# A shared expert with its weights stationary, and a new order of work on every engine

**Trace summary.** How to read it: one execution, slowest core, us unless ns; L and a number is a source line. 1 busy time by engine, 2 the same in 40 slices (tenths; PEclk the granted TensorE clock), 3 DMA queues, 4 the chain that set the end, 5 groups by cost and what they waited for, 6 DMA issues and landing times.

```text
span 437.0 us, 4860 instructions
## 1 busy us (share of the span) xinstructions
PE 395.8 (91%) x1250; PEld 190.4 (44%) x1250; DVE 186.8 (43%) x711; ACT 184.1 (42%) x385; POOL 130.9 (30%) x122
## 2 busy tenths in 40 slices
PE   4907699999979999999999999999999999999980
PEld 2402354444445553455445444444544444444430
DVE  3899788589877668765162101111100111111000
ACT  2576369362556286263423333333333333323320
POOL 1110000010162153202223244444444443444221
PEclk9965989999989999999999999999999999999996
DMA  7999460144874085405716455555555555555332
GB/s 239 355 387 387 171 205 1 24 120 113 267 180 66 8 220 134 82 4 128 160 24 92 75 91 95 96 97 94 94 96 96 97 98 97 97 90 85 64 40 38
DMA packets 30466, 53.67 MB, mean 123 GB/s; under 512 B 4774, under 2 KB 8102, under 8 KB 30438
## 3 DMA queue, kind: packets, MB, share of 16 engines
q0 software_dynamic: 11040, 24.81, 33.1%
q1 hardware_dynamic: 19398, 28.53, 18.9%
HBM read 29.93 MB, written 23.40 MB: 122 GB/s over the span
## 4 chain that ended last, share of the span: by engine, by line
PE 80%; DVE 7%; DMA 6%; ACT 2%; issue 1%; SPq 1%; POOL 0%; POOLq 0%; ACTq 0%
PE gate_up L992 40%; PE down L1013 20%; PE turned_x L972 4%; PE front L903 3%; PE turned_h L1000 3%; PE front L917 2%; DMA out_dram<-y_sb,idx 2%; PE front L909 2%; DMA w_gu<-in_ctx_dram 2%; DVE ge_words L1313 1%; PE front L901 1%; DMA x_rows<-payl 1%; DMA xg<-x_rows,idx 1%; PE turned_h L886 1%; PE turned_x L917 1%
## 5 line engine op out<-in xcount | busy, mean ns | idle before, releaser
L992 PE MATMUL gate_up<-w_gu,xT 128*128 x312 | 141.0, 595 | 0.0
L491 POOL DMA_INDIRECT out_dram<-y_sb,idx x39 | 61.9, 1587 | 120.5 <-ACT y_sb L661 63.1
L1550 DVE SCALAR_TENSOR_TENSOR h<-gate_up,p_t,silu 128x256 f32<-128x256 f32 x39 | 18.9, 484 | 164.2 <-ACT silu L634 159.1
L992 PEld LDWEIGHTS gate_up<-w_gu,xT 128*128 128x128 f32 x312 | 56.9, 192 | 58.2 <-issue 58.2
L1013 PE MATMUL down<-w_dn,hT 128*128 x156 | 73.9, 596 | 0.9 <-ACT hT L643 0.9
L992 PE MATMUL gate_up<-w_shgu,xT 128*128 128x512 f32 x128 | 58.5, 600 | 0.0
L661 ACT ACTIVATE y_sb<-down,gates 128x512 f32<-128x512 f32 x55 | 37.7, 687 | 46.1 <-PE down L1013 38.5
L634 ACT ACTIVATE silu<-gate_up,p_t 128x256 f32<-128x256 f32 x39 | 18.5, 474 | 86.6 <-PE gate_up L992 86.6
L475 POOL DMA_INDIRECT xg<-x_rows,idx x39 | 39.7, 1019 | 34.6 <-DMA x_rows<-payl 18.1
L1013 PEld LDWEIGHTS down<-w_dn,hT 128*128 128x128 f32 x156 | 27.0, 190 | 24.4 <-issue 24.4
L992 PEld LDWEIGHTS gate_up<-w_shgu,xT 128*128 128x128 f32 x128 | 23.8, 193 | 25.8 <-issue 25.6
(11 more groups left out here) (175 smaller groups left out, 415.3 us busy)
## 6 DMA issues: line engine op xcount, KB each, us to landing
w_gu<-in_L_ffn_gate_up_w_dram SPq DMA_DIRECT2D x8, 1024.0 KB, 12.5
xs<-in_x_dram SPq DMA_DIRECT2D x4, 1024.0 KB, 7.7
w_dn<-in_L_ffn_down_w_dram SPq DMA_DIRECT2D x8, 512.0 KB, 12.7
out_dram<-xs SPq DMA_DIRECT2D x4, 1024.0 KB, 7.5
x_rows<-x SPq DMA_DIRECT2D x4, 1024.0 KB, 4.8
out_dram<-y_sb POOLq DMA_DIRECT2D x16, 256.0 KB, 4.1
w_gu<-in_ctx_dram SPq DMA_DIRECT2D x4, 256.0 KB, 8.2
xg<-x_rows,idx POOLq DMA_INDIRECT x39, 4.2
```

Source lines behind the costliest of these rows:

```text
L491: G.indirect_dma_start(out=out[0:2 * N, :] if t < EARLY else out[:, :], out_offset=bass.IndirectOffsetOnAxis(ap=idx[:, t:t + 1], axis=0), ...
L992: mm = TE.matmul(g_b[j % 2][:, :], xT[:, x_slot(j), c], w, start=(c == 0), stop=(c == DC - 1))
L1550: V.scalar_tensor_tensor(h[:, :], g_b[j % 2][:, I:F2], p_t[:, t % XG:t % XG + 1], silu[:, :], ALU.mult, ALU.mult).then_inc(h_ready, 1)
```

**Starting point.**

| | before |
|---|---|
| time, median of 3 runs | 440.01 us (438.99 to 441.61) |
| the profiled execution's own time | 438.85 us |
| its span in the trace | 437.0 us |
| TensorE (PE) busy | 395.8 us (91%) |
| TensorE weight loads (PEld) busy | 190.4 us (44%) |
| VectorE (DVE) busy | 186.8 us (43%) |
| ScalarE (ACT) busy | 184.1 us (42%) |
| GpSimd (POOL) busy | 130.9 us (30%) |
| mean granted TensorE clock | 0.961 |

**Reference program.**

```python
sim = einsum('bhnd,bhmd->bnm', Q, K) / (sqrt(d) * H)
A = sigmoid(sim) * (sim >= top_k(sim, 153)[..., -1:])
A = (A + swapaxes(A, -1, -2)) * 0.5
x = x + tanh(g_xattn) * ((1 - gamma) * layernorm(x) + gamma * A)
z = layernorm(x)                                   # rows of 512
shared = silu(z @ shared_gate_w) * (z @ shared_up_w) @ shared_down_w
top_val, top_idx = top_k(z @ router_w, 2)          # 8 experts
probs[t, top_idx] = sigmoid(top_val)
gate, up = split((probs.T[:, :, None] * z) @ gate_up_w)   # per expert, 512 -> 256 + 256
expert_out = (silu(gate) * up) @ down_w
x = x + tanh(g_ffn) * (shared + expert_out.sum(0))
```

**Change tried.** The S jobs swap operands: a 128x128 block of the weights is stationary and the 128 tokens move, so that gate and up come out turned, features on partitions. VectorE then writes the product straight into `hT`, and `turn_h` and `turned_h` remain for M jobs only. The stores of rows, payload and base get one semaphore per batch. All six lists of calls (SyncE's transfers, GpSimd, ScalarE, TensorE, VectorE) are rearranged; the pieces below are those around the first batches.

```diff
@@ TensorE: up, turn_h, down
-                for c in range(DC):
-                    if kind == "S":
-                        w = w_shgu[:, c, :]
-                    else:
-                        w = w_gu[:, bass.ds(experts[n] * (DC * F2) + c * F2, F2)]
-                    mm = TE.matmul(g_b[j % 2][:, :], xT[:, x_slot(j), c], w, start=(c == 0), stop=(c == DC - 1))
+                if kind == "S":
+                    for f in range(F2 // P):
+                        for c in range(DC):
+                            mm = TE.matmul(g_b[j % 2][:, f * P:(f + 1) * P], w_shgu[:, c, f * P:(f + 1) * P],
+                                           xT[:, x_slot(j), c], start=(c == 0), stop=(c == DC - 1))
+                else:
+                    for c in range(DC):
+                        mm = TE.matmul(g_b[j % 2][:, :], xT[:, x_slot(j), c],
+                                       w_gu[:, bass.ds(experts[n] * (DC * F2) + c * F2, F2)], start=(c == 0),
+                                       stop=(c == DC - 1))
                 mm.then_inc(gu_ps, 1)
...
             def down(j):
                 kind, n = JOBS[j]
-                pe.wait_ge(ht_done, j + 1)
+                if kind == "S":
+                    pe.wait_ge(h_ready, j + 1)
+                else:
+                    pe.wait_ge(ht_done, m_count(j) + 1)
@@ VectorE: gate
                 else:
-                    V.tensor_tensor(h[:, :], g_b[j % 2][:, I:F2], silu[:, :], ALU.mult).then_inc(h_ready, 1)
+                    if j >= 2:
+                        dve.wait_ge(y_ps, j - 1)
+                    V.tensor_tensor(hT[:, j % 2].rearrange("p c t -> p (c t)"), g_b[j % 2][:, I:F2], silu[:, :],
+                                    ALU.mult).then_inc(h_ready, 1)
@@ SyncE: order of transfers
+            load_scalars()
             load_ctx(0)
             load_wqk()
-            load_scalars()
...
             load_gu(5)
+            load_gu(6)
             store_base(0)
-            load_gu(6)
             store_rows(0)
             store_rows(1)
-            load_gu(7)
-            load_x(2)
-            store_base(1)
             store_payload(0)
             store_payload(1)
+            store_base(1)
+            load_x(2)
+            load_gu(7)
             load_x(3)
@@ VectorE: order, first two batches
-            sim_stats(1)
             move(0, 3)
...
             check_search(0)
+            sim_stats(1)
             mask_sim(0)
+            first_probe(1)
             count(1, 0)
             move(1, 0)
+            add_adjacency(0)
+            row_affine(1)
+            normal_in(0)
             count(1, 1)
             move(1, 1)
-            add_adjacency(0)
-            normal_in(0)
...
             sum_pairs(0)
+            weigh_experts(1)
             rank_tokens(1)
             gate(4)
...
-            weigh_experts(0)
             count(2, 2)
-            place_columns(0)
-            weigh_experts(1)
@@ TensorE: order, from the first shared jobs
             turn_x2(0, 1)
-            pe.wait_ge(sim_ready, 11)
             up(0)
+            up(1)
...
-            turn_h(0)
-            sim_tile(3, 0)
-            up(2)
             pe.wait_ge(x2t_done, 4)
             check_search(1)
-            turn_h(1)
+            pe.wait_ge(sim_ready, 14)
+            route(0)
+            up(2)
             down(0)
```

More of the change, by code:

```diff
@@ L299, in flamingo_gated_block @@
         scattered = sem("scattered")
-        rows_out = sem("rows_out")
-        payload_out = sem("payload_out")
-        base_out = sem("base_out")
+        rows_out = [sem(f"rows_out_{b}") for b in range(B)]
+        payload_out = [sem(f"payload_out_{b}") for b in range(B)]
+        base_out = [sem(f"base_out_{b}") for b in range(B)]
         dummy_out = sem("dummy_out")
@@ L409, in _ @@
             store_payload(3)
-            sp.wait_ge(rows_out, 16 * B)
-            sp.wait_ge(payload_out, 16 * B)
-            sp.wait_ge(base_out, 16 * B)
+            for b in range(B):
+                sp.wait_ge(rows_out[b], 16)
+                sp.wait_ge(payload_out[b], 16)
+                sp.wait_ge(base_out[b], 16)
             sp.wait_ge(dummy_out, 32)
@@ L464, in gather @@
                     pool.wait_ge(plan_ready, 1)
-                    pool.wait_ge(rows_out, 32)
-                    pool.wait_ge(payload_out, 32)
+                    for b in range(2):
+                        pool.wait_ge(rows_out[b], 16)
+                        pool.wait_ge(payload_out[b], 16)
                     pool.wait_ge(dummy_out, 32)
@@ L469, in gather @@
                     pool.wait_ge(plan_ready, 2)
-                    pool.wait_ge(rows_out, 16 * B)
-                    pool.wait_ge(payload_out, 16 * B)
+                    for b in range(2, B):
+                        pool.wait_ge(rows_out[b], 16)
+                        pool.wait_ge(payload_out[b], 16)
                 if t >= XG:
@@ L507, in _ @@
             gather(1)
+            shared(3)
             gather(2)
-            shared(3)
+            gather(3)
             root_of_rows(2)
             shared(4)
-            gather(3)
-            spread(3)
             shared(5)
@@ L516, in _ @@
             shared(6)
-            root_of_mixed(2)
+            gather(5)
+            spread(3)
             shared(7)
-            gather(5)
             gather(6)
             gather(7)
+            gather(8)
+            root_of_mixed(2)
+            root_of_rows(3)
             scatter(0)
-            root_of_rows(3)
             scatter(1)
             scatter(2)
-            gather(8)
             scatter(3)
@@ L535, in _ @@
             scatter(6)
+            shared(19)
             gather(9)
-            shared(19)
+            gather(10)
             shared(20)
-            gather(10)
             shared(21)
@@ L671, in _ @@
             sim_of(0, 0)
+            sim_of(0, 1)
             turned_ctx(1)
[L673 removed]
             sim_of(0, 2)
             sim_of(0, 3)
+            turned_ctx(2)
             turned_q(1)
[L677 removed]
             sign(0, 0)
[L679 removed]
             sign(0, 1)
[L681 removed]
             sign(0, 2)
[L683 to L684 removed]
             sign(0, 3)
             affine(0)
+            sim_of(1, 0)
+            value(0, (0, 1))
+            sim_of(1, 1)
+            sim_of(1, 2)
+            turned_ctx(3)
+            value(0, (2, 3))
             turned_q(2)
[L688 to L689 removed]
+            sim_of(1, 3)
             sign(1, 0)
[L691 removed]
+            sign(1, 1)
             sim_of(2, 0)
             sim_of(2, 1)
[L694 removed]
+            value(1, (0, 1))
+            turned_q(3)
             sim_of(2, 2)
[L696 removed]
+            sim_of(2, 3)
+            sim_of(3, 0)
             normal(0, 0)
[L698 removed]
             normal(0, 1)
             turned_x2(0, 0)
[L701 removed]
+            sign(1, 2)
+            turned_x2(0, 1)
+            sign(1, 3)
             normal(0, 2)
[L703 removed]
             normal(0, 3)
[L705 removed]
             silu_of(0)
+            affine(1)
             turned_x2(0, 2)
+            turned_x2(0, 3)
             silu_of(1)
[L709 to L713, removed]
+            sim_of(3, 1)
             value(1, (2, 3))
+            y_of(0)
             silu_of(2)
[L716 to L723, removed]
             turned_logits(0)
@@ L732, in _ @@
             turned_x2(1, 3)
-            sign(2, 1)
[L734 to L738, removed]
-            y_of(3)
[L740 to L744, removed]
+            y_of(1)
+            y_of(2)
+            sign(2, 0)
+            turned_logits(1)
+            sim_of(3, 2)
+            value(2, (0, 1))
+            probs(1)
+            silu_of(4)
@@ L745, in _ @@
+            sim_of(3, 3)
+            silu_of(5)
+            sign(2, 1)
+            sign(2, 2)
+            y_of(3)
+            silu_of(6)
+            y_of(4)
             sign(2, 3)
-            y_of(4)
-            silu_of(6)
-            turned_h(5)
             silu_of(7)
             turned_rows(0)
-            value(2, (0, 1))
-            turned_h(6)
             turned_rows(1)
+            y_of(5)
+            y_of(6)
+            silu_of(8)
+            turned_rows(2)
             affine(2)
-            turned_rows(2)
@@ L771, in _ @@
+            normal(2, 2)
             silu_of(11)
             turned_x2(2, 0)
-            normal(2, 1)
-            normal(2, 2)
+            turned_x2(2, 1)
+            y_of(8)
+            normal(2, 3)
             sign(3, 1)
-            normal(2, 3)
-            turned_x2(2, 1)
             turned_x2(2, 2)
+            turned_x2(2, 3)
+            sign(3, 2)
+            turned_h(10)
+            sign(3, 3)
+            affine(3)
+            y_of(9)
+            turned_logits(2)
             turned_h(11)
@@ L780, in _ @@
             silu_of(12)
-            sign(3, 2)
-            turned_x2(2, 3)
-            y_of(9)
+            value(3, (0, 1))
+            y_of(10)
+            y_of(11)
+            turned_rows(4)
```

(265 more changed lines are left out.)

100 lines of the change are left out of this document (43 added, 57 removed).

**After the run.** The kernel now needs 2.5% less time.

The changed kernel takes 428.86 us (median of 4 runs, 428.23 to 429.17) where the kernel before took 439.50 us beside it: a ratio of 0.9753, 95% interval 0.9709 to 0.9796, or 10.6 us less. The profiled execution has a span of 427.3 us (437.0 before).

What follows compares the result with a forecast made beforehand. The prediction took TensorE as the bound from about 55 us on, with VectorE and the transfers before that. Its sum was 440.0 - 3.5 - 2 - 2 = 432.5 us, between 424 and 442 us.

Steps and rivals of the forecast that it cites:

- 3.5 us of transposes: Shared jobs on TensorE: turn_h goes, 16 x 0.22 = 3.5 us saved.
- 2 us at the first gather: TensorE's wait at 122.69 us for the first gathered rows: payload weighed and stored earlier, 2 us saved.
- 2 us from an earlier start of the shared jobs: First shared job, from 9.5 idle us of TensorE in 30 to 55 us: batch 0's adjacency moves ahead, 2 us saved.
- TensorE sets the pace, except for a wait at about 120 us: From about 55 us TensorE is busy nearly always, except 3 us of a 30 us stretch idle awaiting first gathered rows.
- The shared up stays near 3.44 us: Shared jobs' up: 32 records of 128 columns replace 8 of 512; loads fit beside them, so still about 3.44 us.
- The fear that weight loads which do not hide would add 22 us: Shared up: float32 products do not hide loads, about 0.15 us a record, 22 us added, about 454 us; slower 0.14.
- the round trip through ScalarE: Shared jobs: 16 ScalarE copies and the round trip behind them go with turn_h; no size of its own.

Runs made afterwards that it cites:

- the first placement: Changed kernel with the operand swap alone undone, turn_h and turned_h put back at places chosen by hand: 443.16 us, ratio 1.0073.

**Why the prediction was right or wrong.**

It forecast 432.5 us, from three gains: 3.5 us of transposes, 2 us at the first gather, 2 us from an earlier start of the shared jobs. The kernel took 428.86 us. Direction and range held, but one step failed and others were mis-sized. That the sum came within 3.6 us is in part luck: it counted too much for the transposes, too little for the two pieces of order, and nothing for the clock and for what swap and orders do together.

**The main cause** is that TensorE, the bound from 55 us on, stands still less and runs at a higher clock in the first 140 us. Between 30 and 55 us its idle time fell from 9.5 to 5.2 us and its granted clock rose from 0.70 to 0.83, between 110 and 140 us from 3.0 to 0.3 us and from 0.94 to 1.00. The new orders do most of this by themselves: with them and the old operands the same stretches had 4.6 and 0.8 us of idle time at clocks of 0.85 and 1.00, and the kernel took 434.50 us against 440.17 us, 5.7 us less. The rest, at most 5.6 us (434.50 to 428.86 us), came only when the operands were swapped as well; the two parts add up to 11.3 and not to 10.6 us because the kernel before took 440.17 us beside the one run and 439.50 us beside the other. Two pieces were measured by themselves: weighing and storing the payload early in the old kernel gave 3.0 us (437.11 against 440.07 us), and putting batch 0's adjacency back behind one probe count in the new kernel cost 3.3 us (432.14 against 428.86 us). They stand on different kernels and are not a sum, and the other moves in the lists were not taken apart.

**TensorE sets the pace, except for a wait at about 120 us:** this was right. A delay of 3.0 us of the first shared job came out as 3.3 us at the end.

**The shared up stays near 3.44 us:** this was nearly right: 3.57 us. The fear that weight loads which do not hide would add 22 us was not borne out. Records of 128 columns (two to a float32 product) follow one another by 0.112 us instead of 0.1075 us, 2.1 us over 16 jobs, which the sum left out. The Trainium skill, "TensorE: Matmul & The Clock Gate", Part 2 "What happens when you issue a matmul", says that TensorE pulls a weight load ahead of running products where it goes to the background weight buffer; the trace agrees that loads run beside products, with 32 loads of 0.19 us and 32 products in 3.6 us. The Trainium skill, on the same page under "LDWEIGHTS (loading the stationary operand)", puts a load at columns / 1.2 ns, by which 128 columns are an estimate of 107 ns; the distance of 0.112 us from one load's start to the next is near it.

**16 transposes' time, 3.5 us, goes, and the round trip through ScalarE with it:** this is the step that failed. Taken alone in the old orders, the swap made the kernel 11.3 us slower (451.39 against 440.07 us). hT, the buffer that the down product reads, has two places; when VectorE writes it, VectorE and not ScalarE waits for the down product of two jobs back, and it stood 24.6 us doing so, with routing and the threshold search behind it. With four places for hT the wait was gone, and the swap alone took 439.22 against 440.17 us: about 1 us less, not clear of no change, where 1.4 us of TensorE are saved (16 jobs, each with 0.22 us of transposes less and 0.13 us of up more). So of the 3.5 us of transposes 2.1 us went back into the longer up, and the round trip alone gave nothing that the run could tell. The prediction put nothing on the wait that the diff adds to VectorE. The changed kernel keeps the two places and the wait, but its orders put it where it costs little. VectorE stood 11.7 us for down products there, in two waits behind 198 us, and TensorE was busy for all of the 60 us from 200 to 260 us. The longer of the two on VectorE's timeline of after:

```profile
207.76 0.42 DVE L1535 TENSOR_TENSOR hT<-gate_up,silu 128x256 f32<-128x256 f32 x1 [9.76 <-PE down L1007]
```

The Trainium skill, "TensorE: Matmul & The Clock Gate", Part 2, says that TensorE is the only engine that reorders. The trace of the swap alone agrees for VectorE: one-hots that did not need the down product began 0.34 us after the start of the write that did, behind its wait of 6.42 us.

**2 us at the first gather, by moving the payload ahead of probe counts and of large transfers:** this was mis-sized, 3.0 us with the payload early in the old kernel, and half of its reason was wrong. In the kernel before, the payload stores were not held by the large transfers ahead of them in the queue: each was issued within 0.03 us of the end of VectorE's write (109.15 and 112.01 us). It was VectorE's order that made the payload late. The transfers in flight may have slowed the landing of the second store, 5.34 us before and 1.75 us after; that was not run by itself. Once the payload is early the plan holds the gather.

**2 us from an earlier first shared job:** this was right by the start, 57.12 us before and 55.23 us after. The piece behind it weighs more: with batch 0's adjacency put back behind the probe count, the new orders start at 58.26 us, later than the old, and the kernel takes 3.3 us more.

**What the sum lacked** is the clock and what both halves do together. With the same TensorE work, the new orders lowered its busy time by 2.1 us (395.8 to 393.7 us), with less idle time and a higher granted clock in the same stretches. And the swap, worth about 1 us in the old orders, is worth up to 5.6 us in the new ones (434.50 to 428.86 us). In the two profiled executions, 4.5 us apart, TensorE's busy time is 2.1 us lower with the swap (393.7 to 391.6 us) and its idle time 2.4 us lower (38.1 to 35.7 us). In the run without the swap 2.8 us of TensorE's waits ended with the copy or the write of h; the changed kernel has none of these. How much of the 5.6 us a better placement of the transposes would give back stays open.

**What to carry to other kernels.**

When a result is written straight to where it is read, look at who now waits for the buffer: a wait moved from an engine with spare time onto one that also feeds the critical path can cost many times the work saved (here 11.3 us for 1.4 us). More places in the buffer took that cost away here, and so did orders that put the wait where nothing urgent stood behind it. One half of a change can lose alone and gain with the other, so measure both halves before crediting either, and do not take the first placement of what was put back for the answer (443.16 us, then 434.50 us). Where one engine is the bound to the end, a delay of its start comes out whole (3.0 us gave 3.3 us here), and idle time there can cost busy time as well: with less of it the same TensorE work took 2.1 us less.

**What the runs showed of the hardware that was not expected.**

Float32 products with 128 moving columns and a new 128x128 weight load for each record run at 0.112 us a record, 4% above the rate of 512 columns with a load each (0.43 us a record). After a stretch in which TensorE waited, its rows ran slower: the first expert job's up in the kernel before, behind a wait of 2.65 us, shows 4.26 us for 8 records, where the changed kernel's, without such a wait, shows 3.60 us. The slow one on TensorE's timeline of before:

```profile
125.15 4.26 PE L992 MATMUL gate_up<-w_gu,xT 128*128 x8
```
